# Third stage of a convolution, state-space and mixture-of-experts kernel: expert products in four 64x64 tiles, gates in row tiles, routing shared with GpSimd, pairs prepared two ahead

### Which function is being tuned?

```python
t = _to_tokens(x)                                  # (16, 1024, 64)
t = t + _L1_attn_ref(_ln_t(t), ...)                # second stage
def _L1_ffn_ref(x, router_w, router_b, expert_w, expert_b):   # third stage, x = _ln_t(t)
    router_probs = jax.nn.softmax(x @ router_w + router_b, axis=-1)
    top_p, top_i = jax.lax.top_k(router_probs, K)             # K = 2 of E = 8
    top_p = top_p / jnp.sum(top_p, axis=-1, keepdims=True)
    expert_out = jnp.einsum('bnd,edc->bnec', x, expert_w) + expert_b
    gathered = jnp.take_along_axis(expert_out, top_i[..., None], axis=2)
    return jnp.einsum('bnk,bnkc->bnc', top_p, gathered)
```

### What does the change do?

All of it is in the third stage.

- The 128x128 weight block becomes one 64x64 block, held in both partition halves. An expert's product for a whole pair is four products in the four 64x64 quarters of the array: the first half's tokens of each image go to the image's own output rows, those of the second half to the rows of the other image.
- The second halves thus come out with the images swapped. A transfer inside SBUF brings X in that order (`x_swap`), the result goes to `y_swap`, and each output transfer becomes two.
- Gates of the two token halves stand in partitions 0 to 63 and 64 to 127 (48 rows used); repeating them, and the bias products, are two row-tile products of 64 rows each. Gated tokens are one VectorE operation of 128x1024 from two banks, eight in a pair.
- Mean subtraction is one product with (identity minus average); ScalarE squares it and copies it to SBUF. GpSimd does the normalising product.
- Of the 23 routing operations of a pair (all but the first pair), 12 go to GpSimd: two with `rank`, the gap, and the nine of `gate_values` and `gate_split`. VectorE keeps 11.
- Mean, variance and router logits are made two pairs ahead, the gates one pair ahead. PSUM is two banks for routing, two times two for repeated gates, two for the output, the last without a second copy.

Below is the core of the diff. The routing helpers keep their operations and are left out, save for who runs them.

```diff
-        banks = [tmp.enter_context(nc.psum_tensor(f"e_bank{b}", [P, HALF], F32)) for b in range(BANKS_E)]
-        out_ps = [tmp.enter_context(nc.psum_tensor(f"e_out{b}", [P, HALF], F32)) for b in range(2)]
...
-                    pe.matmul(out_ps[h][:, :], w_expert[:, e, :], gated[:, n % RING_E, :],
-                              start=False, stop=(e == EXPERTS - 1), skip_group_check=True).then_inc(s_expert, 1)
...
+RING_E = 3
+RESULT_IN, LOGITS_IN, SECOND_IN, CHOICE_IN = 0, 0, 1, 3
+CENTRE_IN, VAR_IN, GATES_IN = 1, 3, 6
...
+        route_ps = tmp.enter_context(nc.psum_tensor("e_route", [P, 2, HALF], F32))
+        rep_ps = [tmp.enter_context(nc.psum_tensor(f"e_rep{b}", [P, 2, HALF], F32)) for b in range(2)]
+        out_ps = tmp.enter_context(nc.psum_tensor("e_out", [P, 2, HALF], F32))
...
+                def centred(p):
+                    wait(pe, s_logits_in, p)
+                    wait(pe, s_gates_t, p - 1)
+                    for h in range(2):
+                        mm = pe.matmul(route_ps[:, h, :], centre[:, :], k.X[:, p, half_cols(h)], start=True, stop=True)
+                    mm.then_inc(s_mean, 1)
...
+                def router(p):
+                    pe.wait_ge(s_tok, p + 1)
+                    for b in range(BLK):
+                        mm = pe.matmul(route_ps[:, 0, b * 2 * EXPERTS:(b + 1) * 2 * EXPERTS], tokens[:, p % TOKENS, b * P:(b + 1) * P],
+                                       w_router[:, :], start=True, stop=True)
+                    mm.then_inc(s_logits, 1)
...
+                def transpose_gates(p):
+                    pe.wait_ge(s_route, (p + 1) * N_ROUTE)
+                    pe.wait_ge(s_log, min(p + 2, PAIRS))
+                    for b in range(QB_U):
+                        for x in range(2):
+                            mm = pe.matmul(route_ps[rows(x), 1, b * P:(b + 1) * P], gate_parts[:, x * QB_U + b, :], ident16[:, :],
+                                           start=True, stop=True)
+                    mm.then_inc(s_gates_ps, 1)
...
+                def repeat_gates(p, e):
+                    n = p * EXPERTS + e
+                    if e == 0:
+                        pe.wait_ge(s_gates_t, p + 1)
+                    wait(pe, s_gated, n - 1)
+                    for x in range(2):
+                        mm = pe.matmul(rep_ps[n % 2][:, x, :], selector[rows(x), e * P:(e + 1) * P], gates_t[rows(x), p % 2, :],
+                                       start=True, stop=True)
+                    mm.then_inc(s_rep, 1)
...
+                def bias(p):
+                    wait(pe, s_fin, p * 2)
+                    for part in range(3):
+                        for x in range(2):
+                            pe.matmul(out_ps[:, x, :], be_parts[rows(x), part, :], gates_t[rows(x), p % 2, :],
+                                      start=(part == 0), stop=False, skip_group_check=True)
...
+                def experts(p, e):
+                    n = p * EXPERTS + e
+                    pe.wait_ge(s_gated, n + 1)
+                    for h in range(2):
+                        for img in range(2):
+                            mm = pe.matmul(out_ps[rows(img if h == 0 else 1 - img), h, :], w_expert[rows(img), e, :],
+                                           gated[rows(img), n % RING_E, h, :], start=False, stop=(e == EXPERTS - 1),
+                                           skip_group_check=True)
+                    mm.then_inc(s_expert, 1)
...
+                pe.wait_ge(s_centre, 1)
+                centred(0)
+                variance(0)
+                router(0)
+                centred(1)
+                variance(1)
+                router(1)
+                transpose_gates(0)
+                for e in range(2):
+                    repeat_gates(0, e)
+                for p in range(PAIRS):
+                    bias(p)
+                    for e in range(EXPERTS):
+                        if e + 2 < EXPERTS:
+                            repeat_gates(p, e + 2)
+                        elif p + 1 < PAIRS:
+                            repeat_gates(p + 1, e + 2 - EXPERTS)
+                        experts(p, e)
+                        if e == CENTRE_IN and p + 2 < PAIRS:
+                            centred(p + 2)
+                        if e == VAR_IN and p + 2 < PAIRS:
+                            variance(p + 2)
+                        if e == GATES_IN - 1 and p + 1 < PAIRS:
+                            transpose_gates(p + 1)
+                    if p + 2 < PAIRS:
+                        router(p + 2)
...
+                def square(p):
+                    act.wait_ge(s_mean, p + 1)
+                    wait(act, s_tok, p)
+                    act.activation(ln_buf[:, :, :], route_ps[:, :, :], ACT.Square).then_inc(s_square, 1)
+                def keep(p):
+                    act.activation(xc[:, :, :], route_ps[:, :, :], ACT.Copy).then_inc(s_kept, 1)
+                def rstd(p):
+                    act.wait_ge(s_var, p + 1)
+                    act.activation(ln_buf[:, :, :], route_ps[:, :, :], ACT.Ln, bias=eps[:, 0:1]).then_inc(s_log, 1)
+                    act.wait_ge(s_log, p + 1)
+                    act.activation(ln_buf[:, :, :], ln_buf[:, :, :], ACT.Exp, scale=-0.5).then_inc(s_rstd, 1)
...
+                for p in range(PAIRS - 1):
+                    if p + 2 < PAIRS:
+                        square(p + 2)
+                    gap_exps(p + 1)
+                    if p + 2 < PAIRS:
+                        keep(p + 2)
+                        rstd(p + 2)
+                    keep_gates(p + 1)
...
+                def gated_tokens(p, e):
+                    n = p * EXPERTS + e
+                    dve.wait_ge(s_rep, n + 1)
+                    wait(dve, s_expert, n - RING_E + 1)
+                    dve.tensor_tensor(gated[:, n % RING_E, :, :], tokens[:, p % TOKENS, :].rearrange("p (h t) -> p h t", h=2),
+                                      rep_ps[n % 2][:, :, :], ALU.mult).then_inc(s_gated, 1)
+                def result(p):
+                    dve.wait_ge(s_expert, (p + 1) * EXPERTS)
+                    wait(dve, s_out[p % 2], p // 2 * 64)
+                    dve.tensor_tensor(k.X[:, p, half_cols(0)], k.X[:, p, half_cols(0)], out_ps[:, 0, :], ALU.add).then_inc(s_fin, 1)
+                    dve.wait_ge(s_swapped[p % 2], (p // 2 + 1) * 32)
+                    dve.tensor_tensor(y_swap[:, p % 2, :], x_swap[:, p % 2, :], out_ps[:, 1, :], ALU.add).then_inc(s_fin, 1)
...
+                for p in range(PAIRS):
+                    more = p + 1 < PAIRS
+                    for e in range(EXPERTS):
+                        gated_tokens(p, e)
+                        if e == RESULT_IN and p > 0:
+                            result(p - 1)
+                        if e == LOGITS_IN and more:
+                            add_router_bias(p + 1)
+                            first_value(dve, p + 1)
+                        if e == SECOND_IN and more:
+                            second_value(dve, p + 1)
+                        if e == CHOICE_IN and more:
+                            second_choice(dve, p + 1)
+                result(PAIRS - 1)
...
+            @block.gpsimd
+            def _(pool):
+                def normalise(p):
+                    pool.wait_ge(s_rstd, p + 1)
+                    wait(pool, s_gated, (p - TOKENS + 1) * EXPERTS)
+                    pool.tensor_tensor(tokens[:, p % TOKENS, :].rearrange("p (h t) -> p h t", h=2), xc[:, :, :], ln_buf[:, :, :],
+                                       ALU.mult).then_inc(s_tok, 1)
+                for p in range(2):
+                    normalise(p)
+                for p in range(1, PAIRS):
+                    first_rank(pool, p)
+                    second_rank(pool, p)
+                    gate_values(pool, p)
+                    gate_split(pool, p)
+                    if p + 1 < PAIRS:
+                        normalise(p + 1)
```

More of the change, by code:

```diff
@@ L63, in gate_selector @@
 def gate_selector():
[L65 to L69, removed]
+    sel = np.zeros((2, C, EXPERTS, 2, C), np.float32)
+    for part in range(3):
+        for img in range(2):
+            for e in range(EXPERTS):
+                sel[:, part * 2 * EXPERTS + img * EXPERTS + e, e, img, :] = 1.0
+    return sel.reshape(P, -1)
 DIRS = ("fwd", "bwd")
@@ L129, in pack_moe @@
     w_e, b_e = np.asarray(inputs["L1_ffn_expert_w"]), np.asarray(inputs["L1_ffn_expert_b"])
[L130 to L136, removed]
+    b_expert = np.zeros((2, C, 2, C), np.float32)
+    for half in range(2):
+        for part in range(3):
+            for img in range(2):
+                row = part * 2 * EXPERTS + img * EXPERTS
+                b_expert[half, row:row + EXPERTS, img if half == 0 else 1 - img, :] = b_e
+    w_expert, w_router = np.tile(w_e.transpose(1, 0, 2).reshape(1, C, -1), (2, 1, 1)), np.zeros((2, C, 2, EXPERTS), np.float32)
     for img in range(2):
-        w_expert[img, :, :, img, :] = w_e.transpose(1, 0, 2)
```

(176 more changed lines are left out.)

212 lines of the change are left out of this document (49 added, 163 removed).

### What does the profiler show before the change?

One profiled execution on the slowest core, in us unless ns is written; L12 is line 12 of the kernel. 1 busy time (PEld: TensorE's weight loads), 2 busy tenths in 40 slices (PEclk: granted clock), 3 DMA queues, 4 the chain that ended last, 5 costly groups with the idle time before them and its releaser, 6 DMA issues. The chain is left out here.

```text
span 2604.4 us, 50059 instructions
## 1 busy us (share of the span) xinstructions
PE 2443.6 (94%) x20488; PEld 1445.4 (55%) x20488; DVE 1672.1 (64%) x2296; ACT 1298.8 (50%) x2048; POOL 1721.3 (66%) x1003
## 2 busy tenths in 40 slices
PE   6999999999999999999999699999999999977888
PEld 3445445455455454454554377777777777753343
DVE  5766666666766666667665356766676666665666
ACT  3545555555555555554555365656665666541110
POOL 3767777777877777777778377777777777740000
PEclk9999999999999999999999799999999999998999
DMA  4000000000000000000000000000000000000000
GB/s 108 1 9 1 1 9 1 9 1 1 9 1 1 9 1 9 1 1 9 1 1 1 18 2 10 10 2 10 2 10 10 2 10 10 2 3 8 17 17 25
DMA packets 6116, 22.98 MB, mean 9 GB/s; under 512 B 1264, under 2 KB 1264, under 8 KB 5888
## 3 DMA queue, kind: packets, MB, share of 16 engines
q1 hardware_dynamic: 5600, 18.45, 2.9%
q10 hardware_dynamic: 288, 1.32, 0.2%
HBM read 11.37 MB, written 4.19 MB: 6 GB/s over the span
## 5 line engine op out<-in xcount | busy, mean ns | idle before, releaser
L436 POOL TENSOR_TENSOR sums<-sums,prob 128x1024 f32<-128x1024 f32 x384 | 922.0, 2401 | 260.3 <-ACT prob L467 229.6
L570 DVE TENSOR_REDUCE half_max<-rows 128x2 f32<-128x1024 f32 x508 | 621.9, 1224 | 360.7 <-PE rows L781 359.5
L467 ACT ACTIVATE prob<-scores 128x1024 f32<-128x1024 f32 x512 | 497.9, 1024 | 411.9 <-PE scores L805 404.6
L820 PE MATMUL o_acc<-prob,v_keys 128*64 128x512 f32 x2048 | 487.1, 597 | 0.0
L1667 POOL TENSOR_TENSOR da_mask<-consts,da_high 128x512 fp32r<-128x512 f32 x256 | 304.5, 1189 | 228.3 <-DVE da_low L1494 132.0
L1667 POOL TENSOR_TENSOR da_mask<-consts,da_low 128x512 fp32r<-128x512 f32 x256 | 295.4, 1154 | 0.0
L820 PEld LDWEIGHTS o_acc<-prob,v_keys 128*64 128x64 f32 x2048 | 142.3, 137 | 255.6 <-issue 228.5
L781 PE MATMUL rows<-k_hi,q_hi 64*128 64x512 f32 x1016 | 232.6, 454 | 20.9 <-DVE half_max L570 20.5
L781 PEld LDWEIGHTS rows<-k_hi,q_hi 64*128 64x128 f32 x1016 | 95.5, 184 | 211.6 <-issue 149.2
L436 POOL TENSOR_TENSOR sums<-prob 128x1024 f32<-128x1024 f32 x64 | 151.8, 2371 | 85.4 <-ACT prob L467 85.4
L1532 DVE TENSOR_TENSOR weights<-bank,g 128x512 f32<-128x512 f32 x256 | 159.2, 683 | 72.2 <-ACT bank L1406 69.4
(11 more groups left out here) (225 smaller groups left out, 3737.5 us busy)
## 6 DMA issues: line engine op xcount, KB each, us to landing
taps<-taps SPq DMA_DIRECT2D x16, 256.0 KB, 2.9
out_dram<-X SPq DMA_DIRECT2D x16, 256.0 KB, 3.1
X<-in_x_dram SPq DMA_DIRECT2D x6, 512.0 KB, 10.5
h_cond<-in_L_conv_q_cond_dram SPq DMA_DIRECT2D x16, 128.0 KB, 2.7
X<-in_x_dram SPq DMA_DIRECT2D x4, 256.0 KB, 4.5
h_cond<-in_L_conv_k_a_cond_dram SPq DMA_DIRECT2D x8, 128.0 KB, 2.6
h_cond<-in_L_conv_k_b_cond_dram SPq DMA_DIRECT2D x8, 128.0 KB, 2.9
mamba_weights<-in_w_mamba_dram SPq DMA_DIRECT2D x1, 977.0 KB, 16.4
```

Of the source, the lines that this page charges most:

```text
L436: pool.tensor_tensor(sums[:, u % 2, :, :], so_far, prob[:, t % RING, :, :], ALU.add).then_inc(s_sum, 1)
L467: act.activation(prob[:, t % RING, :, :], scores[t % 2][:, :, :], ACT.Exp, scale=float(C) ** -0.5).then_inc(s_exp, 1)
L570: dve.tensor_reduce(half_max[:, u % 2, :, i // 2, i % 2], rows_at(p, r)[:, :, :], AX_X, ALU.max).then_inc(s_rows_free, 1)
L820: mm = pe.matmul(o_acc[head_rows(x), :], v_keys[:, 1 - m, b, h * C:(h + 1) * C], prob[:, t % RING, x, :], start=(b == 0), stop=(b == STEPS ...
```

### What were the times without the change?

| | before |
|---|---|
| median of three runs | 2601.19 us |
| profiled execution, its own time | 2606.17 us |
| its span | 2604.4 us |
| TensorE (PE) busy, whole span | 2443.6 us (94%) |
| VectorE (DVE) busy | 1672.1 us (64%) |
| GpSimd (POOL) busy | 1721.3 us (66%) |
| ScalarE (ACT) busy | 1298.8 us (50%) |
| start of the third stage (first `e_bank` product) | 2336.40 us |

### What was expected?

The loop through the gates, neither engine alone, was to set the pair: 17 us for 30, so 13 us saved eight times, 104 us, with preparation near 26 us. About 2601 - 103 = 2498 us, range 2480 to 2532.

### Did it help?

New time over old: 0.9671, so faster.

| | before | after |
|---|---|---|
| median | 2601.74 us (2598.02 to 2604.4, 4 runs) | 2515.26 us (2514.9 to 2516.17, 4 runs) |
| ratio after / before | | 0.9671, 95% interval 0.966 to 0.9683 |
| span of the profiled execution | 2604.4 us | 2512.9 us |
| third stage up to the first repeated gates | 26.1 us | 35.8 us |
| from there to the last pair's first repeated gates (7 pairs) | 218.3 us | 125.3 us |

The change saves 86.5 us; the forecast was 103, and the time lies 17 us above it, inside the range. By the two traces the stage took 268.1 us and takes 181.2: 9.8 us more in its preparation, 93.0 less in seven pairs, 3.6 less at the end.

What follows compares the result with a forecast made beforehand.

Steps and rivals of the forecast that it cites:

- 0.9 us for an expert and all 1,024 tokens: Third stage, expert products: if four 64x64 quarters run side by side, about 0.9 us an expert, some 7.5 us a pair.
- the danger named: Third stage: quarters run one after another, 3.5 us an expert, 36 us a pair, ending near 2650 us; slower had chance 0.025.
- from 25.6 to about 15 us a pair: Third stage, TensorE's work in a steady pair, with cheaper expert products and with repeated gates and bias halved.
- the 16 products of before at 17.4 us: Third stage before the change: expert products take 139.5 us over eight pairs, 17.4 us a pair, half spent on zeros.
- the loop through the gates: Third stage: one pair's first gates through routing, transposes and copy to the next first repeat sets the pair, 17 us.
- The forecast pair of 17 us: Third stage: VectorE's order about 11 us, GpSimd's nine operations 4.2, transposes, ScalarE's copy and first repeat 1.7; 30 us before.
- 104 were forecast: Third stage: 13 us saved in each of eight pairs, 104 us in all.
- The preparation did not stay at 26 us: Third stage's preparation was to stay near 26 us: constants no longer hold ScalarE, but the second pair's work runs ahead.

### Why was the prediction right in direction and range, and 17 us too low?

**Main cause, shown.** The kernel became 86.5 us faster because TensorE's work in the third stage shrank, from 25.7 to 17.6 us of a steady pair (30.1 us before, 18.45 after), and TensorE's order of work sets the pair; the rest of a pair's gain is idle time of TensorE, 4.4 us before and 0.9 after. The largest part is that one expert step now fills all four 64x64 quarters of the array, with both images of both token halves. With whole 128x128 expert blocks put back alone the kernel took 2568.09 us, 54 more than the changed kernel, and a steady pair 24.77 us for 18.45. With gates and bias over all rows again it was 18 us, with the routing back on VectorE 12 us. Each was undone alone, so these are no exact shares. What one operation for a pair's gated tokens, the single mean product and the work two pairs ahead are worth was not tried alone.

**The four quarters do run at once.** The forecast was 0.9 us for an expert and all 1,024 tokens; it is 1.02 us, and the danger named, quarters one after another at 3.5 us, did not come. Filling them is what pays: in the kernel before, two diagonal quarters a step in place of each whole block took 1.01 us for 0.86, and the kernel 19 us longer.

**What TensorE saves was mis-sized.** The forecast had its work fall from 25.6 to about 15 us a pair; it fell to 17.6. Its own terms do not give 15: 9.9 us less for the expert products leaves 15.7, and half of the repeats (16 of 0.22) and of the bias products (1.3 us) takes off another 2.4, so about 13.3. This slip hid part of the miss. The forecast took the 16 products of before at 17.4 us, which was busy time with the modelled ends that overlap the next instruction. Their starts were 0.86 us from the next instruction, 13.8 us in all, and after it is 8 x 1.02 = 8.2: a gain of 5.6 us, where 9.9 was counted. Putting the whole blocks back made the pair 6.3 us longer.

Of the missing 4.3 us, 3.6 are this overlap (17.4 - 13.8); the rest is that an expert takes 1.02 us where the forecast had about 0.9. The repeats likewise take 0.32 us where the forecast halved two of 0.22. Both are what a change of tile shape costs: with two quarters in place of the block in the kernel before, a repeat and its products took 0.24 us more, and where expert steps follow each other without a repeat, four quarters take 0.86 us a step, below the forecast 0.9. So the quarters themselves were priced rightly; the change of shape between them and the repeats was missing from the sum. The Trainium skill, TensorEngine Tiling (Array Packing), section Tiling Modes, says that changing the tiling mode drains TensorE; the traces agree in that each change costs time, about 0.1 to 0.15 us, and do not show the draining itself.

**The step that failed: "Neither engine sets the pair alone; the loop through the gates does."** The forecast pair of 17 us was a chain through VectorE, GpSimd's nine operations, transposes and ScalarE. The loop had about the length forecast: in the trace of the changed kernel it takes 16.8 us without its slack, with GpSimd's nine operations at 3.8 us where 4.2 was estimated. But GpSimd has finished 1.7 us before TensorE reaches the transposes. With only the variance products of TensorE made shorter (in bf16; 2503.35 us, 11 below the changed kernel), its busy time and the pair both fell by 1.38 us, to 17.07 us; with these nine and three more operations of the routing moved to VectorE, where each is shorter, the pair grew by 1.07 us, and the gates were ready 2.5 us before their transposes. Neither fits a pair set by the gates; both fit TensorE's order with VectorE close behind. That the forecast came near is luck: TensorE's order, 18.45 us, is only a little longer than the loop. In the traces the eight pairs save 96.6 us where 104 were forecast: about 7 of the 17 us missed.

**The preparation did not stay at 26 us.** It takes 35.8 us, and that is about 10 of the 17 us missed. The forecast noted that the second pair's work runs ahead of the first gates and gave it nothing. In the trace the gates of the first pair are ready at 2358.2 us, and their transposes start at 2366.24, behind the second pair's router. Part of the length is TensorE's clock in this stretch of waits (granted clock 0.60 over the stretch and 0.50, its lower level of 1.2 GHz, in both routers): with ten unread products put into the waits it rose to 0.83, the preparation took 31.45 us, and the kernel 2510.76 us. The Trainium skill, TensorE: Matmul & The Clock Gate, Part 1 (The HAM clock gate), says that the engine falls to half rate when idle and comes back when busy; this trace agrees, with 16 router instructions at 3.59 us there and 1.90 in a steady pair. In the filled kernel too the gates waited, 5.7 us, for the second router to pass. That the other 5 us are the second pair's place in the order is read from the chain and was not tried alone.

### What carries over to other kernels?

A small tile saves nothing by itself: count the passes of columns, and gather independent products until all quarters of the array are filled in one step. Take what a product costs from start to next start in the timeline, not from a group's busy time, and add 0.1 us or more wherever two tile shapes alternate. When work is prepared further ahead, look at what the first round then waits for, as steady state hides it.

### What did the hardware show that was not expected?

- A change of tile shape costs time in either direction: repeat plus product took 1.08 us with 80x128 and 128x128 shapes, and 1.32 us once the product was 64x64, with the same 512 columns. Without a repeat between them, steps of four quarters, of two, and of one whole block all take 0.86 us.
- Two row tiles wrote the two partition halves of one bank at the same time: both images' quarters of a token half go to the same bank, and a step of two such quarters takes 1.01 us, no longer than four quarters in two banks (1.02 us). One after another they would have taken about twice the 0.86 us of a single product.
- GpSimd's short operations are dearer than its long ones scaled down: 128x128 took 0.41 to 0.46 us (0.48 to 0.52 from start to start), where 2.35 us for 128x1024 gives 0.29. So are VectorE's: 0.29 us for the same (0.33 from start to start), where 1.22 us for 128x1024 gives 0.15.
